# Attention over tokens in 16 equal slots: head pairs in two row halves of the array, the mask of the maxima added on VectorE

## The chip, the cores and the metric

One core of a Trainium2 chip runs the whole program: two attention blocks and two feed-forward blocks, one after the other, 16 batches each. The metric is the device time of one execution in microseconds, the median of several. Engines: TensorE (PE, its weight loads PEld), VectorE (DVE), ScalarE (ACT), GpSimd (POOL), and SyncE (SP), whose queue issues every DMA of these blocks.

## What is computed

The diff touches the third block only, the attention over tokens. For each of 16 batches of 256 tokens by 512 channels, with 32 query heads in 8 groups that share keys and values:

```python
q = q.reshape(b, LQ, G, HPG, HD).transpose(0, 2, 3, 1, 4)      # G=8, HPG=4, HD=16
k = k.reshape(b, LKV, G, HD).transpose(0, 2, 1, 3)
v = v.reshape(b, LKV, G, HD).transpose(0, 2, 1, 3)
scores = jnp.einsum('bgrqd,bgkd->bgrqk', q, k) / jnp.sqrt(jnp.float32(HD))
scores = jnp.where(causal_mask[None, None, None, :, :], -jnp.inf, scores)
scores = jnp.where(padding_mask[:, None, None, None, :], -jnp.inf, scores)
w = jax.nn.softmax(scores, axis=-1)
```

q comes from the layer-normalised x, k and v from the context; the heads' output goes through a projection, a gate and the residual.

## The kernel before

Each f32 operand of a projection or score is split into a high and a low f16 part, and three products (high·high, high·low, low·high) replace one. For the scores the three parts of 16 channels lie under one another: 48 rows for one head. `qst` and `kst` hold these stacks; they are built by writing q and k to DRAM and reading them back (SP, `stack`, L1848).

A step `b` of the block's loop works on four batches at once: scores, exponentials and values of batch b, the maxima of batch b+1, the projections of batch b+2 and the moments of batch b+3; the merge (output projection) is that of batch b-1. Every engine runs its own list in program order; semaphores tie them together.

- **Maxima** (`maximum`, L2020). 32 per batch: one of 16 head pairs j by one of two query chunks qc. `kst` is block diagonal: its two heads lie in different rows and different columns, zeros elsewhere, so one matmul of 96 rows and 512 columns gives both heads' scores. A second matmul of 512 columns adds the mask `hide` through the identity. VectorE then takes the maximum of each head (`reduce`, L2278). Two banks `ps_m` alternate.
- **Shift rows.** The maxima are transposed (`shift_rows`), negated by ScalarE (`shift_copy`) and written by a DMA as one more row of `qst` (`shift_row`, L1882), so that the scores come out with the maximum already taken off. `kst` has a row of ones there.
- **Scores** (`scores`, L2047). 16 groups k per batch: two matmuls of 98 rows and 512 columns (one for each half of a group's heads), and two of 512 columns for the mask. ScalarE's exponential reads both (128 x 1024). Two buffers `ps_s` of two banks alternate.
- **Values** (`values`, L2063): four matmuls in four column groups, f32, for the group before. Every four groups ScalarE copies the result to `od`, and SP writes it out (`values_out`).
- **Merge of batch b-1.** SP gathers sums and denominators back (`gather`, L1897: four `c_ob` and four `c_den` in turn, then it waits for VectorE's reciprocal, writes that to DRAM and reads it back spread over 128 partitions, `c_rb`). GpSimd multiplies and splits (`normalise`), adds the bias to the residual, then splits k and q of batch b+2 (`split_k`, `split_q`), from which SP builds the next stacks.
- **Order.** `MAXIMA_AT` places the 32 maxima in groups 0 to 12, up to three to a group; all projections pass through one bank `ps_x`, in groups 0 to 9.

The first attention block (`attention_over_features`, tensors `a_`) is already written in slots, with pairs of 48-row stacks in rows 0 to 47 and 64 to 111; it isn't touched, and its rows show some of what the new form will do.

Of the kernel before, what the change touches and what calls it, by code (L numbers as in the profile page):

```python
# [1688 lines left out]
def attention_over_tokens(nc, x_in, ctxT_in, x_out, mask, maskT, padding, w, gate_in, ident_in, scratch):  # L1689

# [6 lines left out]
    ROWS = 6 * HD  # L1704
    GROUPS = G * TC
    SCALE = float(HD) ** -0.5

    MAXIMA_AT = [(1, 1, 1), (1, 0, 1)] * 6 + [(1, 0, 1)] + [(0, 0, 0)] * 3
    assert sum(map(sum, MAXIMA_AT)) == PAIRS * TC
    NR = PAIRS * TC  # L1710
    stack_q, stack_k, od_dram, rec_dram = scratch

    with ExitStack() as ctx:
# [25 lines left out]
        rstd = m.sb("rstd", [P, TC], F32)  # L1739
        xn = m.sb("xn", [P, TC, N], F32)  # L1740
# [7 lines left out]
        kst = [m.sb(f"kst{i}", [P, 2, G, S], F16) for i in range(2)]  # L1748
        vt = [m.sb(f"vt{i}", [P, TC, G, 2 * HD], F32) for i in range(2)]
        pt = [m.sb(f"pt{i}", [P, 4, S], F32) for i in range(2)]  # L1750
        mx = m.sb("mx", [P, TC, H], F32)
        shift = m.sb("shift", [H, S], F16)
# [7 lines left out]
        ps_s = [m.ps(f"ps_s{i}", [P, 2, 2 * S], F32) for i in range(2)]  # L1760
        ps_m = [m.ps(f"ps_m{i}", [P, 2, S], F32) for i in range(2)]
# [3 lines left out]
        names = """consts gateld whi wsplit gated onerow zeroed biased xload cload xrld xrb  # L1765
            padf both hidden bnst ve pow xn xhi xsplit chi ctxsplit tile_ready tile_free qhi
            ql khi kl qwr kwr stack0 stack1 p1 red shiftrow p2 ex pv odev odwr obld denld rden
            recwr recld norm onhi on store turn settled""".split()
# [4 lines left out]

# [3 lines left out]
        def start(step):  # L1779
            if fixed(step) and step == 0:  # L1780
                return 12
            if fixed(step) and step >= B - 1:
                return 10 + 9 * (B - 1) - 5 + 2 * (step - B + 1)
            return 10 + 9 * step

        def tile_x(b, c):
            return (5 * b if fixed(b) and b < 2 else start(b - 2) + 1) + c

        def tile_k(b):
            return (2, 7)[b] if fixed(b) and b < 2 else start(b - 2) + 3  # L1790

        def tile_q(b, c):
            return ((3, 8)[b] if fixed(b) and b < 2 else start(b - 2) + 4) + c

        def tile_v(b):
            return 10 if fixed(b) and b == 0 else start(b - 1)

        def tile_merge(b, c):
            if fixed(b) and b >= B - 3:
                return start(b + 1) + (1 if b == B - 3 else 0) + c  # L1800
            return start(b + 1) + 6 + c

        def tile_shift(b):
            if fixed(b) and b < 2:
                return (11, start(0) + 6)[b]
            if fixed(b) and b == B - 1:
                return start(b - 1) + 3
            return start(b - 1) + 8

        def later(b, least=1):  # L1810
            return not fixed(b) or b >= least
# [7 lines left out]
        def _(sp):  # L1819
# [4 lines left out]
            def load(b):  # L1824

                if later(b):
                    sp.wait_ge(s["xn"], b)
                    sp.wait_ge(s["ctxsplit"], b)
                sp.dma_start(x_t[:], chunks(x_in, b)).then_inc(s["xload"], 16)
                sp.dma_start(c_t[:], chunks(ctxT_in, b)).then_inc(s["cload"], 16)  # L1830

            load(0)
            for t, src in ((bq, w["bq"]), (bk, w["bk"]), (ident, ident_in),
# [6 lines left out]
            for k in "kqvo":  # L1840
                sp.dma_start(wf[k][:], w[k].rearrange("(c p) n -> p c n", p=P)).then_inc(s_w[k], 16)
            sp.wait_ge(s["zeroed"], 1)
            for i in range(2):
                for e in range(2):
                    sp.dma_start(kst[i][ROWS + e:ROWS + e + 1, e], ones[:].rearrange("o (j n) -> o j n", n=S)
                                 ).then_inc(s["onerow"], 16)
# [721 lines left out]
```

## Time and profile before

| | |
|---|---|
| median of 3 runs | 3120.3 us (3108.8 to 3123.9) |
| the profiled execution | 3122.17 us, its span 3120.4 us |
| mean granted clock of TensorE | 0.911 of full speed |
| busy over the whole span: PE, DVE, ACT, POOL | 82%, 66%, 54%, 46% |
| one exponential of the block, 128 x 1024, on ScalarE (256 of them) | 1023 ns |
| the block that the diff touches | about 1558 to 2591 us of the span |

The share of busy time over the whole span mixes four blocks. The page's chain that ended last lies in the last block, which the change doesn't touch; so the block is read by itself, from its timelines. In a timeline a row gives the start, the length, the engine, the line, and in brackets the idle time before it with what ended it.

### The profile page before, as it was taken

What the parts mean: (1) busy time and instruction counts of PE and PEld (TensorE: products, weight loads), DVE (VectorE), ACT (ScalarE), POOL (GpSimd) and SP (SyncE); (2) the same over time, 40 slices, a digit from 0 to 9 for tenths busy, and PEclk for the clock granted to TensorE, in tenths of its full rate; (3) what the DMA queues carried; (4) which work ended last, traced back from release to release, by engine and by line L of the source; (5) the groups of instructions that cost most, each with busy time, mean ns of one, the idle gap of its engine ahead of it and who ended that gap; (6) DMA issues with size and microseconds to landing.
All of it is one profiled execution on the core that took longest, in us unless ns stands there. A gap on an engine that the chain in (4) does not pass through costs nothing. (4 is left out here: it accounts for less than half of the span.)

```text
span 3120.4 us, 51121 instructions
## 1 busy us (share of the span) xinstructions
PE 2549.2 (82%) x15736; PEld 1055.6 (34%) x15736; DVE 2068.1 (66%) x2663; ACT 1669.6 (54%) x2418; POOL 1421.8 (46%) x1171
## 2 busy tenths in 40 slices
PE   3899999999983139999849999999999851399998
PEld 0222222222220114444424444444444310155554
DVE  3777887877861978888665455555555406688886
ACT  1577777777772458787603334343343230266665
POOL 6557666665601325555341352342433211266664
PEclk7899999999996559999969999999999975699999
DMA  3344554545532301221141333333333224122121
GB/s 120 103 143 143 154 147 142 155 136 144 143 87 100 105 28 58 64 67 61 55 131 53 116 91 113 111 107 99 111 112 106 76 70 168 55 62 63 61 67 48
DMA packets 271768, 309.88 MB, mean 99 GB/s; under 512 B 39664, under 2 KB 182704, under 8 KB 270384
## 3 DMA queue, kind: packets, MB, share of 16 engines
q1 hardware_dynamic: 271664, 308.59, 32.4%
q8 instruction: 53, 0.87, 0.1%
q14 instruction: 51, 0.42, 0.0%
HBM read 195.70 MB, written 95.42 MB: 93 GB/s over the span
## 5 line engine op out<-in xcount | busy, mean ns | idle before, releaser
L588 DVE TENSOR_REDUCE a_mx<-a_ps_m 128x2 f32<-128x1024 f32 x512 | 620.9, 1223 | 198.4 <-PE a_ps_m L416 196.8
L506 ACT ACTIVATE a_pt<-a_ps_s 128x512 f32<-128x512 f32 x1024 | 556.5, 598 | 226.0 <-PE a_ps_s L430 222.9
L2283 DVE TENSOR_REDUCE c_mx<-c_ps_m 128x2 f32<-128x512 f32 x512 | 345.7, 689 | 222.6 <-PE c_ps_m L2031 214.9
L2186 ACT ACTIVATE c_pt<-c_ps_s 128x1024 f32<-128x1024 f32 x256 | 261.9, 1023 | 350.1 <-PE c_ps_s L2058 350.0
L430 PE MATMUL a_ps_s<-a_qst,a_kst 49*128 49x512 f16 x1024 | 267.5, 396 | 58.1 <-DMA a_qst<-a_shift 39.8
L2410 POOL TENSOR_TENSOR c_ob<-c_ob,c_rb 128x1024 f32<-128x1024 f32 x16 | 37.6, 2350 | 576.4 <-DMA c_rb<-c_recip 542.1
L440 PE MATMUL a_ps_o<-a_pt,a_vt 128*32 128x512 f32 x2048 | 281.0, 621 | 1.0 <-ACT a_od L492 0.6
L416 PE MATMUL a_ps_m<-a_kst,a_qst 48*128 48x512 f16 x1024 | 239.1, 398 | 8.3 <-DVE a_mx L588 8.2
L2029 PE MATMUL c_ps_m<-c_kst,c_qst 96*128 96x512 f16 x512 | 200.1, 391 | 39.8 <-DVE c_mx L2283 38.3
L1662 POOL TENSOR_TENSOR fint_it<-fint_g,fint_v 128x512 f32<-128x512 f32 x128 | 163.0, 1274 | 141.9 <-ACT fint_g L1503 106.1
L1282 POOL TENSOR_TENSOR fmx_it<-fmx_it,fmx_inv 128x2560 f32<-128x2560 f32 (+2 forms) x35 | 144.7, 4135 | 174.2 <-DVE fmx_inv L1220 174.2
L430 PEld LDWEIGHTS a_ps_s<-a_qst,a_kst 49*128 49x128 f16 x1024 | 72.2, 93 | 421.7 <-ACT a_pt L506 351.8
L2031 PE MATMUL c_ps_m<-c_hide,c_ident_b 128*128 128x512 bf16 x512 | 198.6, 388 | 0.0
L2071 PE MATMUL c_ps_o<-c_pt,c_vt 128*32 128x256 f32 x2048 | 165.2, 395 | 9.3 <-ACT c_pt L2186 9.0
L2055 PE MATMUL c_ps_s<-c_qst,c_kst 98*128 98x512 f16 x512 | 155.2, 384 | 3.0 <-DMA c_qst<-c_shift 3.0
L2058 PE MATMUL c_ps_s<-c_hideT,c_ident_b 128*128 128x512 bf16 x512 | 154.0, 382 | 0.0
L1981 PE MATMUL c_ps_x<-c_w_o,c_on_hl 128*128 128x512 f16 x384 | 96.4, 405 | 59.1 <-POOL c_on_hl L2372 58.3
L1092 PE MATMUL fmx_ps_u<-mx_val,fmx_xT 128*128 128x512 bf16 x512 | 132.5, 382 | 13.1 <-DVE fmx_it L1228 12.8
L1443 PE MATMUL fint_ps_g<-ternary_gate,fint_xT 128*128 128x512 bf16 x512 | 133.0, 383 | 5.5 <-ACT fint_xT L1489 4.5
L1092 PE MATMUL fmx_ps_g<-mx_gate,fmx_xT 128*128 128x512 bf16 x512 | 133.1, 383 | 1.7 <-ACT fmx_xT L1128 1.7
L1443 PE MATMUL fint_ps_u<-ternary_val,fint_xT 128*128 128x512 bf16 x512 | 133.2, 383 | 0.0
L1503 ACT ACTIVATE fint_g<-fint_gr 128x512 f32<-128x512 f32 x128 | 80.3, 628 | 88.4 <-DVE fint_gr L1579 88.4
(221 smaller groups left out, 4951.7 us busy)
## 6 DMA issues: line engine op xcount, KB each, us to landing
a_values<-a_od SPq DMA_DIRECT2D x64, 256.0 KB, 2.6
c_values<-c_od SPq DMA_DIRECT2D x64, 256.0 KB, 3.1
a_qst<-a_stack_q SPq DMA_DIRECT2D x192, 64.0 KB, 2.7
a_kst<-a_stack_k SPq DMA_DIRECT2D x192, 64.0 KB, 2.8
c_qst<-c_stack_q SPq DMA_DIRECT2D x192, 64.0 KB, 2.1
a_x_t<-x SPq DMA_DIRECT2D x16, 512.0 KB, 5.4
a_c_t<-ctx SPq DMA_DIRECT2D x16, 512.0 KB, 4.5
a_swp_q<-a_raw_q SPq DMA_DIRECT2D x64, 128.0 KB, 2.1
```

Source lines behind the costliest of these rows:

```text
L416: last = nc.tensor.matmul(ps_m[r % 2][:, e, :], qst[par][at, j, P * qc:P * qc + P], kst[par][at, j, :], start=True, stop=True)
L430: nc.tensor.matmul(ps_s[e][:], kst[par][at, j, P * mc:P * mc + P], qst[par][at, j, :], start=True, stop=True).then_inc(s["p2"], 1)
L440: last = nc.tensor.matmul(ps_o[32 * hl:32 * hl + 32, :], vt[par][:, mc, 4 * g + hl, :], pt[k % 2][:, hl, :], start=(mc == 0), stop=(mc == ...
L506: nc.scalar.activation(pt[k % 2][:, 2 * pr + e, :], ps_s[e][:], ACT.Exp, scale=SCALE).then_inc(s["ex"], 1)
L588: nc.vector.reduce_max(mx[:, qc, c, :, j % PR], ps_m[r % 2][:], axis=AX.X).then_inc(s["red"], 1)
L1092: last = nc.tensor.matmul(ps[c % 2][:], xT[par][:, k, :], w[:, k, W * c:W * c + W], start=(k == 0), stop=(k == KC - 1))
L1443: last = nc.tensor.matmul(ps[c % 2][:], xT[par][:, k, :], w[:, k, W * c:W * c + W], start=(k == 0), stop=(k == KC - 1))
L2029: nc.tensor.matmul(ps_m[r % 2][:], qst[par][0:ROWS, j, P * qc:P * qc + P], kst[par][0:ROWS, :, j // 2, :], start=True, stop=False)
L2031: nc.tensor.matmul(ps_m[r % 2][:], ident_b[:], hide[par][:, qc, :].unsqueeze(1).broadcast_to([P, 2, S]), start=False, stop=True).then_inc( ...
L2071: last = nc.tensor.matmul(ps_o[32 * j:32 * j + 32, half_:half_ + S], vt[par][:, kc, g, :], pt[k % 2][:, j, :], start=(kc == 0), stop=(kc = ...
L2186: nc.scalar.activation(pt[k % 2][:], ps_s[k % 2][:].rearrange("p e (r n) -> p (e r) n", n=S), ACT.Exp, scale=SCALE).then_inc(s["ex"], 1)
L2283: nc.vector.reduce_max(mx[:, qc, j:j + PAIRS + 1:PAIRS], ps_m[r % 2][:], axis=AX.X).then_inc(s["red"], 1)
```

## The change

The block is rewritten in the form of the first one.

1. A batch's work is 16 equal slots. Each has the scores of one group, the maxima of one head pair (both query chunks), the values of the group before, and one piece of another item from a table `ITEMS`: v in slots 0 and 1, the transposes of x in 2 and 3, k in 5, q in 6 to 9, the merge in 10, 11, 13 and 14, the shift rows in 4 and 12. `EARLY = 4`: the maxima of a batch run in slots 4 to 15 of the step before and 0 to 3 of its own, and its shift row comes in two parts, for slots 0 to 7 and 8 to 15.
2. The two heads of a pair lie in rows 0 to 48 and 64 to 112 of `qst` and `kst`; `kst` is no longer block diagonal. Scores take two matmuls of 49 rows and 512 columns in different row halves; maxima four of 48 rows and 256 columns.
3. The maxima's mask matmul is gone. VectorE adds `hide` and takes the maximum in one operation, for each head and query chunk.
4. `ps_s` is one buffer, `ps_m` two of two banks. The scores of a slot wait for the exponential of the slot before.
5. ScalarE normalises x instead of VectorE; GpSimd computes its factors. GpSimd's copy to f16 (`high`) is written with two scalar operands instead of one.
6. SP's list is put in another order, the denominators ahead of the sums; start and end are steps of the same form.

```diff
-    ROWS = 6 * HD
-    GROUPS = G * TC
+    PR = PAIRS // 2
+    ROWS = 3 * HD
+    SLOTS = G * TC
+    EARLY = 4
...
-        ps_s = [m.ps(f"ps_s{i}", [P, 2, 2 * S], F32) for i in range(2)]
-        ps_m = [m.ps(f"ps_m{i}", [P, 2, S], F32) for i in range(2)]
+        ps_s = m.ps("ps_s", [P, 2, 2 * S], F32)
+        ps_m = [m.ps(f"ps_m{i}", [P, 2, TC, S], F32) for i in range(2)]
...
-                nc.tensor.matmul(ps_m[r % 2][:], qst[par][0:ROWS, j, P * qc:P * qc + P],
-                                 kst[par][0:ROWS, :, j // 2, :], start=True, stop=False)
-                nc.tensor.matmul(ps_m[r % 2][:], ident_b[:], hide[par][:, qc, :].unsqueeze(1).broadcast_to([P, 2, S]),
-                                 start=False, stop=True).then_inc(s["p1"], 1)
...
+                until(pe, "red", PAIRS * b + j - 1)
+                for qc in range(TC):
+                    for e in range(2):
+                        at = slice(64 * e, 64 * e + ROWS)
+                        last = nc.tensor.matmul(ps_m[j % 2][:, e, qc, :], qst[par][at, j, P * qc:P * qc + P],
+                                                kst[par][at, j // 2, :], start=True, stop=True)
+                last.then_inc(s["p1"], 1)
...
+                until(pe, "ex", SLOTS * b + t)
...
+                for qc in range(TC):
+                    for e in range(2):
+                        at = ps_m[j % 2][:, e, qc, :]
+                        last = nc.vector.tensor_tensor_reduce(at, at, hide[par][:, qc, :], 1.0, HIDE, ALU.add, ALU.max,
+                                                              mx[:, qc, c, e, j % PR:j % PR + 1])
+                last.then_inc(s["red"], 1)
...
-                nc.gpsimd.tensor_scalar(dst, src, 1.0, None, ALU.mult).then_inc(s[sem], 1)
+                nc.gpsimd.tensor_scalar(dst, src, 1.0, 1.0, ALU.mult, ALU.mult).then_inc(s[sem], 1)
```

TensorE, in the loop, around the projection of k, before (numbers at names' ends are buffers):

```order
L2055 MATMUL c_ps_s1<-c_qst0,c_kst0 128x512 x2
L2058 MATMUL c_ps_s1<-c_hideT0,c_ident_b 128x512 x2
L2029 MATMUL c_ps_m0<-c_kst1,c_qst1 128x512
L2031 MATMUL c_ps_m0<-c_hide1,c_ident_b 128x512
L1981 MATMUL c_ps_x<-c_c_hl0,c_w_k 128x256 x12
L2071 MATMUL c_ps_o<-c_pt0,c_vt0 32x256 x4
L2029 MATMUL c_ps_m1<-c_kst1,c_qst1 128x512
L2031 MATMUL c_ps_m1<-c_hide1,c_ident_b 128x512
L2055 MATMUL c_ps_s0<-c_qst0,c_kst0 128x512 x2
```

and now, slot 5 and the start of slot 6:

```order
L2050 MATMUL c_ps_s<-c_qst1,c_kst1 128x512 x2
L2053 MATMUL c_ps_s<-c_hideT1,c_ident_b 128x512 x2
L2036 MATMUL c_ps_m1<-c_kst0,c_qst0 128x256 x4
L2066 MATMUL c_ps_o<-c_pt0,c_vt1 32x256 x4
L1972 MATMUL c_ps_x<-c_c_hl1,c_w_k 128x256 x12
L2050 MATMUL c_ps_s<-c_qst1,c_kst1 128x512 x2
```

The maxima stand in one place of each slot, without a mask product, and the projection comes after the values.

VectorE, in the loop, at the start of a step, before:

```order
L2283 TENSOR_REDUCE c_mx<-c_ps_m0 128x2
L2269 ISA
L2271 REGISTER_ALU
L2273 TENSOR_TENSOR c_vt1<-c_ps_x,c_bv 128x8x16 x2
L2280 REGISTER_ALU
L2283 TENSOR_REDUCE c_mx<-c_ps_m1 128x2
```

and now, the end of slot 0's maxima, the masks, and the start of slot 1's:

```order
L2236 ISA c_ps_m0,c_mx<-c_ps_m0,c_hide0 128x256
L2236 ISA c_mx 128x1
L2188 ISA
L2188 TENSOR_TENSOR c_both<-c_mk,c_pad 128x512
L2191 TENSOR_SCALAR c_hide1<-c_both 128x512
L2194 ISA
L2194 TENSOR_SCALAR c_hideT1<-c_mkT,c_padf 128x256
L2194 ISA
L2194 TENSOR_SCALAR c_hideT1<-c_mkT,c_padf 128x256
L2229 REGISTER_ALU
L2236 ISA c_ps_m1,c_mx<-c_ps_m1,c_hide0 128x256
L2236 ISA c_mx 128x1
```

One reduction of 512 columns has become two operations of 256, each followed by an instruction that only writes out one number per partition; a slot has four such pairs. The masks, which stood at the end of a step, stand in slot 0.

SP, the end of a step in the loop, before (ahead of these rows stands the shift row of the next batch):

```order
L1864 DMA c_stack_q<-c_q_hl1 64x2x256 x4
L1866 REGISTER_ALU
L1872 REGISTER_ALU
L1878 DMA c_kst1<-c_stack_k 16x4x256
L1880 DMA c_qst1<-c_stack_q 16x8x256
```

and now:

```order
L1873 DMA c_qst0<-c_stack_q 16x8x256
L1814 REGISTER_ALU
L1858 DMA c_stack_q<-c_q_hl1 64x2x256 x4
L1814 REGISTER_ALU
L1888 DMA c_values<-c_od 128x2x256
L1880 DMA c_qst1<-c_shift0 1x8x256 x2
L1825 DMA c_c_t<-ctxT 128x4x256
```

The shift row that the next step's first scores need (`c_shift0`) is now the last but one thing in SP's list of a step, behind 12 stack DMAs of batch b+2 and the write of its second q.

## Rows read from the trace of the kernel before

**Rows 1.** Windows: us, busy PE, PEld, DVE, ACT, POOL, then PEclk, DMA.

```profile
1558.00:1652.00 94.00, 43.87 (x227) 20.83 (x228) 60.94 (x85) 8.54 (x17) 32.29 (x21) 0.74 0.38 113
1981.00:2037.00 56.00, 53.15 (x375) 24.10 (x374) 31.09 (x50) 22.02 (x29) 19.95 (x14) 1.00 0.35 109
2554.00:2591.00 37.00, 8.04 (x24) 2.69 (x24) 1.94 (x3) 0.53 (x1) 9.52 (x4) 0.58 0.17 51
```

**Rows 2.** Timeline of VectorE over a step of the changed block.

```profile
1999.61 0.69 DVE L2263 TENSOR_TENSOR c_xT_hl<-c_ps_x,c_xT_hl 128x512 f16<-128x512 f32 x1 [0.47 <-ACT c_xT_hl L2149]
...
2011.20 0.55 DVE L2295 RECIPROCAL c_rden<-c_den 128x64 f32<-128x64 f32 x1 [5.78 <-DMA c_den<-c_values]
...
2026.44 0.31 DVE L2248 BATCH_NORM_AGGREGATE c_mv<-c_stats 128x2 f32<-128x6 f32 x2 [0.15 <-DVE c_stats L2244]
...
2037.30 1.29 DVE L2283 TENSOR_REDUCE c_mx<-c_ps_m 128x2 f32<-128x512 f32 x2 [0.61 <-PE c_ps_m L2031]
2038.85 0.69 DVE L2283 TENSOR_REDUCE c_mx<-c_ps_m 128x2 f32<-128x512 f32 x1 [0.26 <-PE c_ps_m L2031]
...
2045.19 0.68 DVE L2229 TENSOR_TENSOR c_both<-c_mk,c_pad 128x512 f32<-128x512 uint8 x1
...
2052.43 0.49 DVE L2273 TENSOR_TENSOR c_vt<-c_ps_x,c_bv 128x128 f32<-128x128 f32 x2 [0.55 <-PE c_ps_x L1981]
...
2055.77 0.69 DVE L2263 TENSOR_TENSOR c_xT_hl<-c_ps_x,c_xT_hl 128x512 f16<-128x512 f32 x1 [0.47 <-ACT c_xT_hl L2149]
```

**Rows 3.** Timeline of TensorE in the same step, one group's scores and the v projection.

```profile
2038.65 0.59 PE L2055 MATMUL c_ps_s<-c_qst,c_kst 98*128 98x512 f16 x2
2039.08 0.60 PE L2058 MATMUL c_ps_s<-c_hideT,c_ident_b 128*128 128x512 bf16 x2
2039.51 0.38 PE L2029 MATMUL c_ps_m<-c_kst,c_qst 96*128 96x512 f16 x1
...
2050.89 1.50 PE L1981 MATMUL c_ps_x<-c_w_v,c_c_hl 128*128 128x128 f16 x24
```

**Rows 4.** Timeline of TensorE in the first attention block.

```profile
504.79 0.39 PE L430 MATMUL a_ps_s<-a_qst,a_kst 49*128 49x512 f16 x2
505.01 0.38 PE L416 MATMUL a_ps_m<-a_kst,a_qst 48*128 48x512 f16 x2
...
530.78 0.39 PE L430 MATMUL a_ps_s<-a_qst,a_kst 49*128 49x512 f16 x2 [2.01 <-DMA a_qst<-a_shift]
```

**Rows 5.** Timeline of SP's queue in the changed block.

```profile
2001.56 0.38 SPq L1894 DMA_DIRECT2D c_values<-c_od  x1
2003.72 0.68 SPq L1904 DMA_DIRECT2D c_ob<-c_values  x1
...
2011.92 0.35 SPq L1911 DMA_DIRECT2D c_recip<-c_rden  x1
2013.40 2.46 SPq L1915 DMA_DIRECT2D c_rb<-c_recip  x4
...
2037.54 0.33 SPq L1878 DMA_DIRECT2D c_kst<-c_stack_k  x1
...
2042.61 0.43 SPq L1880 DMA_DIRECT2D c_qst<-c_stack_q  x1
...
2045.84 1.24 SPq L1885 DMA_DIRECT2D c_qst<-c_shift  x2
```

**Rows 6.** Timeline of GpSimd in the changed block.

```profile
2018.99 2.35 POOL L2410 TENSOR_TENSOR c_ob<-c_ob,c_rb 128x1024 f32<-128x1024 f32 x1 [35.44 <-DMA c_rb<-c_recip]
2021.54 2.77 POOL L2369 TENSOR_SCALAR c_on_hl<-c_ob 128x1024 f16<-128x1024 f32 x1 [0.20 <-POOL c_ob L2410]
...
2033.05 1.49 POOL L2369 TENSOR_SCALAR c_q_hl<-c_q_f 128x512 f16<-128x512 f32 x1
```

**Rows 7.** Timeline of GpSimd in the first attention block.

```profile
507.03 1.04 POOL L635 TENSOR_SCALAR a_on_hl<-a_ob 128x1024 f16<-128x1024 f32 x1 [0.20 <-POOL a_ob L692]
...
516.13 0.62 POOL L635 TENSOR_SCALAR a_q_hl<-a_turned 128x512 f16<-128x512 f32 x1 [0.28 <-POOL a_turned L681]
```

More of the change, by code:

```diff
@@ L1777, in fixed, with has, until, steps @@
             return isinstance(b, int)
[L1779 to L1811, printed above, removed]
+        def has(b):
+            return not fixed(b) or 0 <= b < B
+        def until(eng, name, count):
+            if not fixed(count) or count > 0:
+                eng.wait_ge(s[name], count)
+        def steps(eng, step):
+            for b in range(-3, 3):
+                step(b, b % 2)
+            with eng.Fori(0, (B - 6) // 2) as i:
+                step(2 * i + 3, 1)
+                step(2 * i + 4, 0)
+            for b in range(B - 3, B + 1):
+                step(b, b % 2)
+        def pair(b, t):
+            return (b + 1, t - EARLY) if t >= EARLY else (b, t + SLOTS - EARLY)
+        def nth(kind, b, c):
+            return (b if kind in "vk" else 2 * b + c) + 1
         def chunks(ap, b):
@@ L1928, in _, with step @@
-            stack(0, 1, 0, False)
-            load(2)
-            stack(1, 0, 1, False)
-            stack(1, 1, 1, False)
-            shift_row(0, 0)
-            def step(b, par, merges=True, projects=True, maxima=True, loads=True):
-                if merges:
+            def step(b, par):
+                first = fixed(b) and b == -1
+                if has(b - 2):
+                    store(b - 2)
+                if first:
+                    stack(b + 1, 1, 1 - par)
+                if has(b - 1):
@@ L1953, in _ @@
[L1953 to L1964 removed]
+                if has(b + 3) and not (fixed(b) and b == -3):
+                    load_x(b + 3)
@@ L1965, in _ @@
+                if has(b):
+                    values_out(b, 1)
+                if has(b + 2):
+                    stack(b + 2, 0, par)
+                    write_q(b + 2, 1)
+                if has(b):
+                    values_out(b, 2)
+                if has(b + 1):
+                    shift_row(b + 1, 0, 1 - par)
+                if has(b + 3) and not (fixed(b) and b == -3):
+                    load_context(b + 3)
+            steps(sp, step)
             store(B - 1)
@@ L2134, in _ @@
+            steps(pe, step)
         @block.scalar
@@ L2207, in _ @@
+            steps(act, step)
         @block.vector
@@ L2356, in _ @@
[L2356 to L2361 removed]
+                    if t in (11, 14) and has(b - 1):
+                        add_residual(b - 1, (t - 11) // 3)
+            steps(dve, step)
         @block.gpsimd
         def _(pool):
[L2365 removed]
+            pool.wait_ge(s["filled"], 1)
```

674 lines of the change are left out of this document (283 added, 391 removed).

## The prediction

> **What bounds the kernel now.** I read the windows by stage first [rows 1]: inside the changed block TensorE is busy 53.15 of 56 us at full granted clock, VectorE 31.1, GpSimd 20, ScalarE 22. Then VectorE's timeline for the length of a step: the same transposed-x subtraction starts at 1999.61 and 2055.77, so a step takes **56.2 us** [rows 2]. TensorE's own timeline shows matmuls of 512 columns end to end, 0.43 us for two [rows 3]. So the block is bound by the sum of TensorE's columns. Its start takes 94 us (1558 to 1652), the 16 steps 902 us (1652 to 2554), its end 37 us [rows 1].
>
> **TensorE after the change.** One matmul of 512 columns costs 0.43 / 2 = 0.218 us [rows 3].
> - The mask product of the maxima goes: 32 x 0.218 = 7.0 us a step.
> - Pairs in row halves: in the first block two such matmuls of 512 columns are followed 0.22 us later by the next pair [rows 4], so a pair costs what one did. Scores: 32 x 0.218 = 7.0 becomes 3.5 us. Maxima: the 7.0 us left become 16 x 4 matmuls of 256 columns. Two overlapped pairs are 0.22 us; but each needs its own weight load, and v's matmuls of 128 columns run at 1.50 / 24 = 0.063 us each [rows 3], so four loads are 0.25 us. I take 0.25, 4.0 us a step.
> - Together 13.5 us less: 53.2 becomes **39.7 us**, about 41 with the small gaps of 16 slots. Had the halves not overlapped it would be 7 us more, 47.
>
> **VectorE after the change.** Now 32 reductions of 0.69 us; then 64 fused operations of 256 columns, each with a read-out of its accumulator. The trace has neither. Bounds of one such piece p: two reductions of 512 columns take 1.29 us, one 0.69 [rows 2], so the second starts 0.60 after the first, and half the columns give at least 0.60 - 0.27 = 0.33. The read-out, one number per partition, is nearest to the small aggregations, two in 0.31 us [rows 2], so up to 0.16: 0.33 to 0.49 if it overlaps the drain of the main operation, 0.42 + 0.18 = 0.60 if both run to their ends. I take **p = 0.47**, as neighbours do overlap here. A step: 64 x 0.47 = 30; the rest of VectorE's work is 31.1 - 32 x 0.69 = 9, less the normalisation of x and its small scale, which move away: 7. Sum 37 us, below 41; VectorE is no longer far from being the bound.
>
> In the Trainium skill, "Vector Engine (DVE) Microarchitecture Reference", section 5.2, built-in and multi-program operations cost 1.04 ns a column and about 75 ns each. By that p would be an estimated 0.42 and my forecast 13 us lower.
>
> **ScalarE** does 16 exponentials of 1.02 us (the table above) and now waits in turn with TensorE for the single `ps_s`: scores 0.85 to their end, 0.1, exponential 1.02, 0.06 back, about 2.0 us a slot, 32 us a step. Only the lightest slots feel it (under 1 us a step). What hides it is maxima, values and the item; the 16 slots average 2.5 us.
>
> **The loop that I think binds.** Gone from TensorE is the cover of a chain that runs from one step's start to the next: values of the last group, `od`, SP, reciprocal, SP, GpSimd, SP's stacks, and only then in SP's list the next batch's first shift row, which slot 0's scores wait for. I sum it from slot 0's scores:
> 1. VectorE's first maxima can start at 1.1 us (scores 0.66, maxima 0.25, 0.2 to arrive). It does five slots of maxima, 20p = 9.4, three mask operations (about 0.6 each, 0.68 for the first), v 0.49, two subtractions of 0.69, the reciprocal 0.55 [rows 2]: 4.35. The reciprocal ends at **14.9**. The denominators are there before: `od` is copied by 2.7, the gather starts 2.16 after its issue, four issues of 0.68 take 2.7, and the last one lands 2 us later [rows 5], about 9.7. So the 5.78 us that VectorE waits for them now [rows 2] goes.
> 2. SP: reciprocal 0.35 plus 0.15, shift row of slots 8 to 15 1.25 (now ahead of `c_rb`), four `c_rb` 2.5, landing 2015.86 to 2018.99 = 3.1 [rows 5, 6]: 7.4, giving **22.3**.
> 3. GpSimd: from 2018.99 to the first q's copy at 2033.05 is 14.06 now [rows 6]. The copies to f16 get the first block's form: 2.77 becomes 1.04, 1.49 becomes 0.62 [rows 6, 7], k's by the same slope about 0.45 less. 14.06 - 1.73 - 0.45 - 0.87 = 11.0, giving **33.3**.
> 4. SP: q 2.6 (four issues like `c_rb`'s), values 0.5, wait for q's landing 1.1, 12 stack issues 2037.54 to 2043.04 = 5.5, second q 2.6, values 0.4, shift row 1.24 [rows 5], 0.5 between them, landing 2.0 (no row shows it alone; from 1.3 to the 3.1 of `c_rb`): 16.4. Slot 0 of the next step at **49.7, say 50 us**.
>
> This beats 41 and 37, so a full step falls from 56.2 to 50, and TensorE stands still some 6 us before each slot 0, waiting for the DMA of `c_shift`. The first block, with the same order of SP's list, has just this wait, 2.01 us [rows 4].
>
> **The sum.** Full steps (merge and projections): 13 x 50 = 650. Step 0 has no merge: its reciprocal chain is absent, 40. Step 14 has no projections but waits in slot 10 for the merge's input (26.6, then 14 us of slots): 41. Step 15 the same with fewer maxima: 38. Together 769 for 902. The start: the maxima of batch 0 no longer stand alone behind both batches' projections, but share slots with the second's; SP's list (two stacks of 5.5 us and three writes behind k and q) lets the first scores start about 83 us after the block's start instead of 94; ends 0 and 20 us earlier. The end stays at 37. 133 + 11 = 144 us less. The profiled execution took 3122.2 us, 2 us above the median, so: 3122 - 144 = **2978 us**.
>
> **Rivals.**
> - *The chain is shorter and the engines' own work binds* (2887). If landings and waits overlap better than I add them, a step is 43 us: 13 x 7 = 91 less. For it: the first block's wait is only 2 us. Against: there GpSimd rotates q and k first, so its steps are longer for other reasons; here 35 us of the chain lie behind the reciprocal, mostly issue time.
> - *Each fused operation and read-out runs to its end* (3013). p = 0.60: VectorE 38.4 + 8, still below the chain, but the chain gets 20 x 0.13 = 2.6 longer, 35 us over 13 steps. In the Trainium skill, "VectorE: DVE Perf Modes", section "The DRAIN you can't avoid", a next operation doesn't start until the pipe is empty, and its rules for authors say to minimise the count of operations rather than fuse. By that rule this is the likely case; the 0.60 between two starts against 0.69 for one speaks against it in this trace.
> - *VectorE becomes the bound and the kernel slower* (3231). A two-stream operation that reads and writes `ps_m` in place is in no row. At one column in two cycles p is 0.33 + 0.27 + 0.16 = 0.76, and with 8 us of other work and gaps 64p + 8 reaches 56.2 at p = 0.75. From there on it is a loss: at p = 0.9 a step is 65.6, steps 0 to 14 take 984, and 984 + 38 - 902 - 11 = 109 us more. At p near 0.75 nothing changes by over 16 us.
> - *The row halves don't overlap in pieces of 256 columns.* TensorE would be at 44 to 47 us, still below 50: the step doesn't do what it says and the time stays 2978.
>
> **How the numbers follow.** Forecast 0.50, shorter chain 0.13, full drain 0.20, slower 0.12, no change 0.05. The measurement can tell about 0.5%, 16 us. Faster by more: 0.83; within: 0.05; slower: 0.12. The range takes in the shorter chain and, above, p = 0.6 with the slowest landing of the shift row (13 x 4.5 = 58 over the forecast) and a start that gains nothing: 2885 to 3070; outside are 0.17.
>
> **What would show it.** A step of 50 us between two like instructions; TensorE's largest wait at slot 0, released by the DMA of `c_shift`, with two 49-row score matmuls 0.22 us apart from what follows; TensorE busy 39 to 41 us a step; GpSimd's copy at 1.04 us; the fused operation at about 0.42 us and pieces 0.47 apart. I am wrong if VectorE is busy throughout a step, if TensorE waits mostly for `c_mx`, or if slot 0 starts without a wait. A granted clock that falls after each standstill would lengthen slots 0 to 4 and with them the chain; after sparse work it is down to 0.58 [rows 1], and I count it inside the range.

## The result and the profile after

The changed kernel takes **3037.3 us** (median of 4 runs, 3028.9 to 3041.1) against 3122.1 us (3108.8 to 3132.6) for the kernel before on the same chip: a ratio of 0.973 with a 95% interval of 0.970 to 0.976, 85 us less. The forecast was 2978, with 2885 to 3070 around it. The profiled execution took 3041.1 us, its span is 3039.3 us.

The window of one full step of the changed kernel, core 0 (us, busy PE, PEld, DVE, ACT, POOL, then PEclk, DMA share, GB/s).

```profile
2067.00:2120.00 53.00, 46.33 (x378) 18.16 (x376) 34.62 (x143) 23.73 (x31) 17.25 (x16) 0.92 0.42 117
```

It answers to the step of before [rows 1]: TensorE was busy 53.15 of 56 us at the full clock, now 46.33 of 53 at 0.92. No engine is full any more. TensorE's timeline around one slot 0 shows where the rest is (start, length, engine, line, operation, and in brackets the idle time before it and what ended it).

```profile
2066.76 0.61 PE L2050 MATMUL c_ps_s<-c_qst,c_kst 49*128 49x512 f16 x2 [6.70 <-DMA c_qst<-c_shift]
2067.30 1.03 PE L2053 MATMUL c_ps_s<-c_hideT,c_ident_b 128*128 128x512 bf16 x2
...
2069.82 1.46 PE L1972 MATMUL c_ps_x<-c_w_v,c_c_hl 128*128 128x128 f16 x12
...
2072.98 0.84 PE L1972 MATMUL c_ps_x<-c_w_v,c_c_hl 128*128 128x128 f16 x12
...
2113.54 0.64 PE L2066 MATMUL c_ps_o<-c_pt,c_vt 128*32 128x256 f32 x8
2119.66 0.61 PE L2050 MATMUL c_ps_s<-c_qst,c_kst 49*128 49x512 f16 x2 [5.48 <-DMA c_qst<-c_shift]
```

Slot 0 waits for the shift row, and after the standstill the same matmuls take nearly twice as long: the mask pair 1.03 for 0.60, v's twelve 1.46 for 0.84. That is the lower of the clock's two levels, 1.2 GHz for 2.4, until about 2071; in other steps it reaches up to 6.5 us into the step.

TensorE's longest wait in the steady stretch (1650 to 2400 us; total, times, longest) is in the same place:

```profile
PE c_ps_s L2050 <- DMA c_qst<-c_shift: 81.5, 14, 7.5
```

TensorE stands 81.5 us in 14 places for the shift row's DMA. The chain behind it, in the same step: VectorE first.

```profile
2069.07 0.43 DVE L2236 CUSTOM_DVE_ANT_0 c_ps_m<-c_ps_m,c_hide 128x256 f32<-128x256 f32 x1 [7.75 <-PE c_ps_m L2036]
2069.41 0.14 DVE L2236 DVE_READ_ACCUMULATOR2_ANT c_mx<- 128x1 f32 x1
2069.41 0.47 DVE L2236 CUSTOM_DVE_ANT_0 c_ps_m<-c_ps_m,c_hide 128x256 f32<-128x256 f32 x1
...
2070.56 1.36 DVE L2188 TENSOR_TENSOR c_both<-c_mk,c_pad 128x512 f32<-128x512 uint8 x1
2071.96 2.24 DVE L2191 TENSOR_SCALAR c_hide<-c_both 128x512 bf16<-128x512 f32 x1
2074.12 0.60 DVE L2194 TENSOR_SCALAR c_hideT<-c_mkT,c_padf 128x256 bf16<-128x256 uint8 x2
...
2083.23 0.55 DVE L2249 RECIPROCAL c_rden<-c_den 128x64 f32<-128x64 f32 x1
```

The fused operations start 0.38 us apart (0.34 behind the first of four) and the read-out of the accumulator costs nothing of its own: it starts with the next operation. Then SP, in its queue's rows, and GpSimd:

```profile
2083.96 0.35 SPq L1905 DMA_DIRECT2D c_recip<-c_rden  x1
...
2086.08 2.50 SPq L1912 DMA_DIRECT2D c_rb<-c_recip  x4
...
2102.93 2.61 SPq L1858 DMA_DIRECT2D c_stack_q<-c_q_hl  x4
...
2116.52 1.46 SPq L1880 DMA_DIRECT2D c_qst<-c_shift  x2
```

```profile
2070.34 1.04 POOL L2288 TENSOR_SCALAR c_c_hl<-c_c_t 128x1024 f16<-128x1024 f32 x1 [16.59 <-DMA c_c_t<-ctxT]
2071.47 2.45 POOL L2291 TENSOR_TENSOR c_c_hl<-c_c_t,c_c_hl 128x1024 f16<-128x1024 f32 x1
2091.69 2.35 POOL L2332 TENSOR_TENSOR c_ob<-c_ob,c_rb 128x1024 f32<-128x1024 f32 x1 [17.77 <-DMA c_rb<-c_recip]
...
2101.61 1.16 POOL L2291 TENSOR_TENSOR c_q_hl<-c_q_f,c_q_hl 128x512 f16<-128x512 f32 x1
```

From slot 0 (2066.76): reciprocal done at 17.0, GpSimd starts at 24.9, its first query is split at 36.0, slot 0 again at 52.9. Over steps 1 to 13 (from the first exponential of step 1 to that of step 14) a step takes **53.6 us**; in the kernel before 57.2. From the block's first exponential to its last store it is 861.9 us for 936.5, 74.6 less. The start gives another 6: the first exponential comes at 1647.7 for 1653.8 (in the runs below it lies anywhere from 1614 to 1658, so they are compared by the step).

### The profile page after: what moved, and what is told of

It reads as the page before. It is cut to its first block and busy times, and to the rows that moved or that the text cites. A ratio compares the mean times of both kernels' runs of the same rounds, so it can differ in the third digit from the quotient of the medians.

```text
span 3039.3 us, 52698 instructions
## 1 busy us (share of the span) xinstructions
PE 2416.7 (80%) x15697; PEld 957.9 (32%) x15768; DVE 2127.4 (70%) x4149; ACT 1694.7 (56%) x2466; POOL 1346.6 (44%) x1219
## 5 line engine op out<-in xcount | busy, mean ns | idle before, releaser
L2236 DVE CUSTOM_DVE_ANT_0 c_ps_m<-c_ps_m,c_hide 128x256 f32<-128x256 f32 x1024 | 403.3, 457 | 289.7 <-PE c_ps_m L2036 277.8
L2050 PE MATMUL c_ps_s<-c_qst,c_kst 49*128 49x512 f16 x512 | 105.2, 407 | 94.9 <-DMA c_qst<-c_shift 87.6
L2053 PE MATMUL c_ps_s<-c_hideT,c_ident_b 128*128 128x512 bf16 x512 | 164.7, 405 | 0.0
L2236 DVE DVE_READ_ACCUMULATOR2_ANT c_mx<- 128x1 f32 x1024 | 144.9, 141 | 0.0
L1503 ACT ACTIVATE fint_g<-fint_gr 128x512 f32<-128x512 f32 x128 | 80.0, 626 | 87.6 <-DVE fint_gr L1579 87.6
L2288 POOL TENSOR_SCALAR c_c_hl<-c_c_t 128x1024 f16<-128x1024 f32 x16 | 17.6, 1101 | 241.4 <-DMA c_c_t<-ctxT 241.4
```

The source lines that it names most:

```text
L2053: last = nc.tensor.matmul(ps_s[:, e, :], ident_b[:], hideT[par][:, kc, :].unsqueeze(1).broadcast_to([P, 2, S]), start=False, stop=True)
L2236: last = nc.vector.tensor_tensor_reduce(at, at, hide[par][:, qc, :], 1.0, HIDE, ALU.add, ALU.max, mx[:, qc, c, e, j % PR:j % PR + 1])
```

## The experiments

All ratios are against the kernel before, timed on the same chip. Where nothing else is said the kernel is the changed one with one edit.

### The copy's form undone, and the copy's form alone

```diff
-                nc.gpsimd.tensor_scalar(dst, src, 1.0, 1.0, ALU.mult, ALU.mult).then_inc(s[sem], 1)
+                nc.gpsimd.tensor_scalar(dst, src, 1.0, None, ALU.mult).then_inc(s[sem], 1)
```

> Changed kernel, with GpSimd's rounding copy back in the form of the kernel before (one multiplication by 1.0 in place of two). Chain theory: the copies of the queries and of the merged values stand on the chain (reciprocal, SyncE, GpSimd, SyncE), and each costs 1.73 and 0.87 us more in the old form, about 3 us a step: 13 x 3.05 = 40 us more, near 3077. Rival (GpSimd is not on the path; PE or VectorE set the step): within 10 us of 3037, while the rows of the copies lengthen all the same.

Measured: 3105.9 us, ratio 0.997 (0.994 to 0.9998). Step 58.3 us. The page's row of the wait, with its total of 119.7 us for 87.6 in the changed kernel, and one of GpSimd's copies:

```profile
L2050 PE MATMUL c_ps_s<-c_qst,c_kst 49*128 49x512 f16 x512 | 107.7, 417 | 127.0 <-DMA c_qst<-c_shift 119.7
```

```profile
2065.35 2.77 POOL L2288 TENSOR_SCALAR c_on_hl<-c_ob 128x1024 f16<-128x1024 f32 x1 [0.20 <-POOL c_ob L2332]
```

GpSimd is busy a third of a step, yet 3.05 us of its work cost 4.7 us a step. Its copies are on the chain. All the rest of the change, mask, row halves, slots and SP's order together, gains almost nothing with the old copies; a full step is even 1.1 us longer than the 57.2 of the kernel before, and what is gained lies in the start and in the first and last steps. Row halves and slots were not undone each by itself, so what either is worth stays open. The converse, the kernel before with only this line in its new form:

> The kernel before, with one edit: GpSimd's rounding copy in its new form (two multiplications by 1.0). The copies get shorter as in the changed kernel: 2.77 to 1.04, 1.49 to 0.62, 0.85 to 0.40. If the copies alone make the gain (the changed kernel with the old copies lost nearly all of it): 13 steps of 3 to 4.7 us, 3050 to 3075 us. Rival (in the kernel before PE has 53.15 us of work in a step of 56, so a shorter chain finds PE right behind it, and the gain needs both the short copies and the lighter PE): 1 to 2 us a step, 3090 to 3110 us.

Measured: 3089.8 us, ratio 0.992 (0.990 to 0.993); step 55.4 us. Its window of one step:

```profile
1982.00:2037.00 55.00, 53.26 (x376) 24.26 (x374) 29.29 (x50) 22.19 (x28) 16.16 (x13) 1.00 0.36 111
```

There the copies alone bring some 25 us and meet TensorE's 53.3 us. So the copies alone give 25 us, the rest alone 7 to 9, both together 85: one shortens the chain, the other TensorE's list, and each is worth little while the other holds the step. The rest of the change does more than lighten TensorE: its order of SP's list also lengthens the chain, as the run with the early shift row shows below.

### More work for TensorE

```diff
-                for qc in range(TC):
+                for _ in range(2):
+                    for qc in range(TC):
```

> Changed kernel, with each head pair's four matmuls of the maxima issued twice, into the same place: PE has 16 x 0.32 = 5 us more a step and nothing else changes. Chain theory: PE's last work of a step ends 5.5 us ahead of the next slot 0 and takes the 5 us up; only slots 0 to 4, which stand ahead of the reciprocal, can pass some on (at most 5 x 0.32 = 1.6 us): 0 to 20 us more, 3037 to 3057. Rival (PE's work sets the step): 5 us a step and more, 75 us more in all, near 3112. With it the standstill ahead of slot 0 should shrink to nearly nothing, so the clock's dip at slot 0 may go too, which would give 1 us back.

Measured: 3030.9 us, ratio 0.973 (0.968 to 0.979), the changed kernel's own. Step 53.9 us. TensorE's waits from 1664 to 2365 us:

```profile
PE c_ps_s L2051 <- DMA c_qst<-c_shift: 50.1, 14, 5.3
PE c_ps_x L1998 <- DVE c_vt L2221: 2.7, 4, 1.6
```

The wait for the shift row fell from 81.5 to 50.1 us and the one for `c_vt` from 13.1 to 2.7, so some 3 of the 5 us a step went into standing time; the higher clock, 0.95 for 0.92 in a window of one step, gave back most of the rest. TensorE does not set the step.

### The shift row ahead of the second stack

```diff
                     values_out(b, 1)
+                if has(b + 1):
+                    shift_row(b + 1, 0, 1 - par)
                 if has(b + 2):
                     stack(b + 2, 0, par)
                     write_q(b + 2, 1)
                 if has(b):
                     values_out(b, 2)
-                if has(b + 1):
-                    shift_row(b + 1, 0, 1 - par)
```

> Changed kernel, with one SyncE move: the shift row that the next step's slot 0 waits for is issued right behind values_out(b, 1), ahead of stack(b + 2, 0), write_q(b + 2, 1) and values_out(b, 2). Chain theory (SP's order and GpSimd's split of the queries hold the next slot 0): in the changed kernel the row is issued at 2116.52, and the issues that it now passes begin at 2105.72, so the row goes out some 10 us earlier; the standstill of 5 to 7 us ahead of slot 0 goes, slot 0 runs at the full clock, and the step falls from 53.6 to 45 to 48 us, the end of PE's own work plus what is left of the chain: 13 x 6 to 8 us, 2935 to 2960 us in all. Rival (PE or VectorE set the step and the wait is only what is left over): within 10 us of 3037.

Measured: 2989.7 us, ratio 0.959 (0.953 to 0.964); step 50.3 us. The order of SP's queue alone gives some 45 us (0.973 to 0.959). It is less than expected, and TensorE's waits over four steps (1972 to 2172) say why:

```profile
PE c_ps_x L1972 <- POOL c_on_hl L2291: 9.9, 4, 3.7
PE c_ps_x L1998 <- DVE c_vt L2220: 3.0, 2, 1.6
PE c_ps_s L2050 <- DMA c_qst<-c_shift: 2.2, 2, 1.8
```

The standstill ahead of slot 0 is gone; the same chain (reciprocal, SP, GpSimd) now meets TensorE in slot 10, where the merge waits for `c_on_hl`. The clock is 0.97. The order of SP's list changed one thing more: the context comes later, GpSimd's split of it starts 3.7 us or more behind VectorE's masks, and these take 1.7 us in every step, in their old place, for 3.5 to 4.3 in the changed kernel.

### The masks out of GpSimd's way, first place

```diff
-                    if t == 0 and has(b + 1):
-                        masks(b + 1, 1 - par)
...
+                    if t == 3 and has(b + 1):
+                        masks(b + 1, 1 - par)
```

> Changed kernel, with VectorE's masks(b + 1) moved from slot 0 to slot 3, out of the time in which GpSimd splits the context (2070.34 to 2075.6 in the step at 2067). Contention theory: the two mask operations, 1.36 and 2.24 us there against 0.68 and 0.43 in the kernel before, get shorter by 2 us or more in sum, the reciprocal of slot 4 and with it the whole chain to the next slot 0 come 2 us earlier: 13 x 2 = 26 us less, near 3010. Rival (the mask operations cost the same wherever they stand, or something else takes up the 2 us): within 8 us of 3037, and the rows of the masks stay at 3.6 us.

Measured: 3052.5 us, ratio 0.979 (0.973 to 0.985), no faster than the changed kernel and if anything slower; step 54.4. The operations did get short, as VectorE's timeline shows:

```profile
2024.59 0.69 DVE L2188 TENSOR_TENSOR c_both<-c_mk,c_pad 128x512 f32<-128x512 uint8 x1 [0.24 <-DVE c_xT_hl L2211]
2025.32 0.43 DVE L2191 TENSOR_SCALAR c_hide<-c_both 128x512 bf16<-128x512 f32 x1
2025.66 0.61 DVE L2194 TENSOR_SCALAR c_hideT<-c_mkT,c_padf 128x256 bf16<-128x256 uint8 x2
```

but from the first exponential to the reciprocal it is 15.5 us on average for 14.8 (steps 1 to 13). The likely reading, which no run separates, is that the masks lay beside TensorE's slow first matmuls in slot 0, while in slot 3 nothing lies beside them and the reciprocal of slot 4 stands behind them. The contention was real; that its 2 us were on the path was wrong.

### The mask of the maxima back on TensorE

```diff
+                    for e in range(2):
+                        nc.tensor.matmul(ps_m[j % 2][:, e, qc, :], ident_b[:], hide[par][:, qc, :],
+                                         start=True, stop=False)
...
-                                                kst[par][at, j // 2, :], start=True, stop=True)
+                                                kst[par][at, j // 2, :], start=False, stop=True)
...
-                        last = nc.vector.tensor_tensor_reduce(at, at, hide[par][:, qc, :], 1.0, HIDE, ALU.add, ALU.max,
-                                                              mx[:, qc, c, e, j % PR:j % PR + 1])
+                nc.vector.reduce_max(mx[:, :, c, :, j % PR], ps_m[j % 2][:].rearrange("p e q n -> p q e n"),
+                                     axis=AX.X).then_inc(s["red"], 1)
```

> Changed kernel, with the mask of the maxima back on TensorE: ahead of each head pair's four score matmuls four mask matmuls (identity times hide, 128 x 256 each) open the sum, and VectorE takes one plain maximum over the 1024 columns in place of four operations that add and take the maximum. All else (slots, row halves, copies, queues) stays. PE has 16 x 4 x 0.11 = 7 us more a step; VectorE 16 x (1.53 - 1.3) = 4 us less. Chain theory (the step is the chain reciprocal, SyncE, GpSimd, SyncE, which this does not touch): PE's last work ended 5.5 us ahead of the next slot 0, so it takes up 5.5 of the 7 us, and slots 0 to 4 pass on up to 2 us: 1 to 3 us a step, 3050 to 3080 us. Rival 1 (PE sets the step): 7 us a step and more, near 3130. Rival 2 (VectorE's four operations set the pace of a slot): the step shortens and the time falls below 3030.

Measured: 3068.0 us, ratio 0.984 (0.980 to 0.988); step 55.9, 1 to 3 us over the changed kernel as the chain theory had it, and VectorE's work is 7 us a step less without any gain. Two windows and the row between them; the first window lies within steps that nothing disturbed, the second holds a standstill of 2.44 us:

```profile
1844.00:1898.00 54.00, 54.00 (x440) 23.65 (x438) 27.57 (x31) 23.95 (x31) 16.91 (x16) 1.00 0.42 115
1898.00:1959.00 61.00, 58.56 (x462) 24.85 (x460) 27.48 (x33) 25.35 (x33) 16.93 (x16) 0.97 0.35 103
```

```profile
1903.12 0.39 PE L2055 MATMUL c_ps_s<-c_qst,c_kst 49*128 49x512 f16 x2 [2.44 <-issue]
```

Undisturbed steps take 54.5 us with TensorE busy all through; eight steps in the middle of the block take 55.6 to 58.5 (the last section has more on this). With the shift row early as well:

> The run with the shift row moved ahead (2990 us, 50.3 us a step), with the mask of the maxima back on TensorE as four mask matmuls ahead of each pair's scores, and one plain maximum on VectorE. In the changed kernel with its own SyncE order that cost 31 us, and the undisturbed steps took 54.4 us with PE busy all through. If those 54.4 us are PE's own work, the earlier shift row brings nothing here: 54.4 to 56 us a step, 3045 to 3070 us, and moving the mask to VectorE is worth 4 to 5 us a step once the chain is out of the way, twice what it is worth in the changed kernel. Rival (chain still counts with the mask on TensorE): 51 to 53 us a step, 3005 to 3030 us.

Measured: 3040.8 us, ratio 0.977 (0.972 to 0.982); step 55.5, again 54.5 where undisturbed. The shift row, worth 3.3 us a step with the mask on VectorE, is worth 0.4 here. So the operation in the title is worth 2.2 us a step (some 31 to 36 us) in the changed kernel and 5.1 (some 51 to 57) once the chain is out of the way, 4.2 of it against the undisturbed steps. That somewhat overstates it: in TensorE's rows a masked half of a head pair takes 0.53 us, so the pair 1.06 for 0.32, where the mask product of before cost 0.44 a pair. The added matmuls take all rows of the array, between others that take half of them, and each such change costs some 0.1 us here (see the account of the prediction below).

```profile
2068.96 0.38 PE L2037 MATMUL c_ps_m<-c_hide,c_ident_b 128*128 128x256 bf16 x2
...
2069.49 0.39 PE L2037 MATMUL c_ps_m<-c_hide,c_ident_b 128*128 128x256 bf16 x2
```

### The same chain, further up

SP's first half stack moved into the wait ahead of the gather, the second `write_q` behind the gather, the shift row ahead of `write_k`:

```diff
+                late = not fixed(b) or b >= 0
...
                     values_out(b - 1, 3)
+                if has(b + 1) and late:
+                    stack(b + 1, 0, 1 - par)
+                if has(b - 1):
                     gather(b - 1)
+                if has(b + 1) and late:
+                    write_q(b + 1, 1)
...
+                if has(b + 1) and late:
+                    shift_row(b + 1, 0, 1 - par)
```

> Changed kernel, with SyncE's order changed further than the shift row alone: the twelve loads of the first half stack fill SyncE's wait ahead of the gather (they follow values_out(b - 1, 3)), write_q(b + 1, 1) follows the gather, and the shift row of the next slot 0 goes out ahead of write_k and write_q(b + 2, 0). With the shift row alone moved the step is 50.2 us; PE waits there 2.7 us a step in slot 10 for the normalised values, and the row still goes out only after write_q(b + 2, 0). Chain theory: both waits hang on the reciprocal, which hangs on the gather; the gather comes some 8 us earlier, the reciprocal finds its data waiting in slot 4, the wait in slot 10 goes: the step falls to 46 to 48 us, PE's own work: 2925 to 2960 us. Rival (PE's work at 50 us is already the bound, and the waits would be made up elsewhere): within 8 us of 2990.

Measured: 2989.2 us, ratio 0.960 (0.958 to 0.961), no better than the shift row alone; step 49.7. The wait in slot 10 had gone (0.6 us in four steps), but another had come (2008 to 2208 us):

```profile
PE c_ps_x L2006 <- DVE c_vt L2228: 10.8, 4, 3.2
```

At the full clock slot 0 no longer hides the masks, which in most steps run beside GpSimd's split again (4.3 us from the first to the last, about 2 in the other steps); `keep_v` stands behind them and the transposes of x behind that. After this wait TensorE is at the lower clock for 3.4 to 6.9 us of each step. The reciprocals one slot earlier:

> As the run with the gather moved ahead, and VectorE takes the reciprocals in slot 3 in place of slot 4. If the chain from the reciprocal still touches the path there (a wait of PE in slot 10), up to 2 us a step less than that run, some 25 us. If its data are not there by slot 3, VectorE waits for them ahead of slot 4's maxima and PE behind it: up to 3 us a step more. If PE's own work already sets the step: within 5 us of that run.

Measured: 2991.3 us, ratio 0.961 (0.959 to 0.963), step 50.0: nothing. Then the masks away from GpSimd's split, in slots 6 and 7, on top of the early gather:

```diff
-                    if t == 0 and has(b + 1):
-                        masks(b + 1, 1 - par)
+                    if t == 6 and has(b + 2):
+                        masks(b + 2, par)
+                    if t == 7 and has(b + 1):
+                        masks_T(b + 1, 1 - par)
```

> The run with the gather moved ahead, with one further edit: VectorE's masks are made in two parts in slots 6 and 7 (the one for the maxima two blocks ahead, the transposed one for the scores one block ahead), where GpSimd has nothing to do, in place of slot 0, where its split of the context runs beside them. With the gather early the steps were 48.4 and 50.8 us by turns, the mask operations took up to 4 us in place of 1.9, PE stood 2.7 us a step ahead of the x transposes for VectorE's keep_v, which is queued behind the masks, and the clock was 0.93 to 0.96. Contention theory: the mask operations go back to 0.69, 0.43 and 0.61 us, keep_v comes in time, PE loses neither the 2.7 us nor the clock: 46.5 to 48 us a step, 2945 to 2970 us. Rival (PE's work with its clock sets 50 us, whatever stands in slot 0): within 8 us of 2990.

Measured: 2996.0 us, ratio 0.962 (0.959 to 0.966), step 51.2: a miss again, though every mask operation was back at 0.69, 0.43 and 0.61 us and the stretch from first exponential to reciprocal fell to 13.2 us. The `c_vt` wait had gone, and slot 10's was back: 13.7 us in four steps. SP's queue tells why:

```profile
2086.72 2.48 SPq L1900 DMA_DIRECT2D c_ob<-c_values  x4
2089.54 2.58 SPq L1858 DMA_DIRECT2D c_stack_q<-c_q_hl  x4
...
2093.17 0.37 SPq L1905 DMA_DIRECT2D c_recip<-c_rden  x1
```

The reciprocal was ready at 2090.0 and its write stood until 2093.2 behind the query writes that the early gather had brought there. What VectorE had gained was lost at SP. The same addition to TensorE as before, now on this kernel:

> The run with masks in slots 6 and 7, with each head pair's four matmuls of the maxima issued twice, the same addition of 16 x 0.32 = 5 us a step that cost nothing in the changed kernel (3031 us against 3037). Theory: with the SyncE chain gone PE sets the step, so the same addition now shows in full: 4 to 5 us a step, 55 to 70 us more than the run without it. Rival (something else still bounds the step at 47 to 50 us): under 2 us a step, below 25 us more.

Measured: 3037.4 us, ratio 0.975 (0.971 to 0.978), step 53.9: 41 us and 2.7 us a step more, where it had cost nothing before. The number lies between the two theories, and the trace favours the rival: 17 of the 35 us are standstills of 4.0 to 4.6 us ahead of every second slot 0 in the middle of the block, with nothing that the profile shows to wait for (the last section has more on this), and TensorE still waits 1.7 to 4.3 us for `c_on_hl` in slot 10. So TensorE is near the path, but not yet the bound. The last run moves `write_q` and `load_x` behind the spread of the reciprocals:

```diff
                     gather(b - 1)
-                if has(b + 1) and late:
-                    write_q(b + 1, 1)
-                if has(b + 3) and not (fixed(b) and b == -3):
-                    load_x(b + 3)
...
                     spread(b - 1)
+                if has(b + 1) and late:
+                    write_q(b + 1, 1)
```

> The run with masks in slots 6 and 7, with SyncE's write_q(b + 1, 1) and load_x(b + 3) moved from between the gather and the write of the reciprocals to behind the spread of the reciprocals. There the gather went out 9.5 us behind slot 0 and the reciprocal was taken at 15.1, but its write went out only at 18.8, behind four writes of the queries (2.6 us) and the load of x, and PE stood 3.4 us a step in slot 10 for the normalised values. Theory (what is left of the same chain): the write goes out 3 us earlier, PE's wait in slot 10 goes, and the step falls from 51 to 47 to 48.5 us: 13 x 2.5 to 4 = 30 to 50 us less, 2945 to 2965 us. Rival (some other part of SyncE's queue or the clock takes it up again, as in the two runs before): 2980 to 3000 us.

Measured: **2932.1 us** (median of 5, 2927.3 to 2938.0), ratio 0.943 (0.941 to 0.945); step **45.9**. Its queue in the same place, TensorE's waits over 200 us, and a window:

```profile
2054.61 2.47 SPq L1900 DMA_DIRECT2D c_ob<-c_values  x4
2059.37 0.35 SPq L1905 DMA_DIRECT2D c_recip<-c_rden  x1
...
2061.70 2.52 SPq L1912 DMA_DIRECT2D c_rb<-c_recip  x4
```

```profile
PE c_ps_x L2007 <- DVE c_vt L2232: 2.0, 2, 1.0
PE c_ps_m L2045 <- DVE c_mx L2248: 1.8, 4, 0.7
...
PE c_ps_x L1981 <- POOL c_on_hl L2305: 0.8, 2, 0.5
```

```profile
2058.00:2106.00 48.00, 47.49 (x407) 19.16 (x406) 35.26 (x156) 25.17 (x33) 16.98 (x16) 1.00 0.46 130
```

TensorE is busy 47.5 of 48 us at the full clock, and 46.6 of 48 on average over four such windows. Its own list now sets the step as far as its waits tell; no run added work to this version to test it. It takes some 93 to 105 us less than the changed kernel (by the ratios and by the medians).

## Why the prediction came out as it did

The direction, the mechanism and the place were right: not TensorE, not VectorE, but the chain reciprocal, SP, GpSimd, SP, shift row. Doubling the maxima on TensorE and lightening VectorE changed nothing for the better; moving the shift row in SP's list gave some 45 us. The time was 59 us above the forecast (63 by the profiled execution, from which the forecast was counted), because a **full step was taken at 50 us and took 53.6**: 13 x 3.6 = 47 us of the miss. Step 0 (40, measured 42.9) and steps 14 and 15 (79; 86.2 to the last exponential) are 10 more, the start 5 (6 us less, not 11). By the steps of the sum:

- *TensorE's work, 39.7 to 41 us.* Too low. It is near 45 us, as the last kernel shows (45.9 a step with almost no waits). The maxima of a pair take 0.32 us for the 0.25 taken, and score and mask pairs 0.32 and 0.54 for 0.22 and 0.44. The row halves do overlap, but the 0.22 was read where one pair in row halves follows another [rows 4]. In the changed kernel's slots the pair stands before matmuls that take all rows. At the full clock a slot's rows are:

```profile
2073.76 0.39 PE L2050 MATMUL c_ps_s<-c_qst,c_kst 49*128 49x512 f16 x2
2074.08 0.60 PE L2053 MATMUL c_ps_s<-c_hideT,c_ident_b 128*128 128x512 bf16 x2
2074.62 0.39 PE L2036 MATMUL c_ps_m<-c_kst,c_qst 48*128 48x256 f16 x4
2074.94 0.64 PE L2066 MATMUL c_ps_o<-c_pt,c_vt 128*32 128x256 f32 x8
```

  The trace of the kernel before had this price one row further on: behind the pair at 505.01 [rows 4] the next matmul takes all rows, and it starts 0.32 us later and not 0.22:

```profile
505.33 0.82 PE L358 MATMUL a_ps_x<-a_c_hl,a_w_k 128*128 128x512 f16 x3
```

  The three differences are 0.27 us a slot, 4.3 us a step, which brings 39.7 to 44.0. Under the chain this cost nothing.
- *VectorE's piece p = 0.47.* Too high: 0.38, inside the bounds but under the chosen value. The full drain (0.60) and VectorE as bound (0.75) are both out. The Trainium skill's 0.42 ("Vector Engine (DVE) Microarchitecture Reference", section 5.2) was nearer, and the rule that the rival took from the Trainium skill's "VectorE: DVE Perf Modes", "The DRAIN you can't avoid", does not hold in these rows: a main operation of 0.47 us is followed by the next after 0.38. The same section of the Trainium skill says that a next operation which is not held starts earlier, and that agrees.
- *Chain, part 1: reciprocal done at 14.9.* Measured 17.0. Three terms were wrong. The first maxima started at 2.3 and not 1.1, since slot 0 ran at the lower clock after its standstill, which the forecast had only as a doubt within the range. The masks took 4.1 us for 1.9, since GpSimd's split of the context ran beside them. And p gave back 20 x 0.09 = 1.8. The remainder, 0.4, is put down to waits between the slots. That this part misses by only 2.1 us is in part luck: the p that was taken too high hid half of what the other two terms left out.
- *Part 2, SP, 7.4: 7.9. Part 3, GpSimd, 11.0: 11.1. Part 4, SP, 16.4: 16.9.* Each good to half a microsecond in this step (in part 3 the row at 2033.05 is the copy of q's second half, not of the first; it starts where the first half's split ends, so the sum holds), and the copies' price in GpSimd's own rows was exact: 2.77 to 1.04, 1.49 to 0.62, 0.85 to 0.41. What it is worth was not seen: 3.05 us counted, 4.7 measured. The other 1.6 us lie ahead of the reciprocal: with the old copies it starts 16.5 us behind the first exponential for 14.8. Slots 0 and 1 are no slower there. But GpSimd's longer copy lies beside the masks, which take 4.6 us on average for 4.0, TensorE waits longer for `c_vt` (21.6 us in all for 13.1), and in nine of twelve steps its clock falls a second time, somewhere between 8.5 and 15.8 us behind the first exponential. The window of such a stretch, and the same place in a step of the changed kernel:

```profile
2046.20:2049.60 3.40, 3.40 (x19) 0.84 (x19) 2.52 (x12) 1.62 (x2) 0.00 (x0) 0.51 0.54 171
2077.80:2081.20 3.40, 3.40 (x34) 1.17 (x32) 3.02 (x12) 2.42 (x4) 0.00 (x0) 1.00 0.57 182
```

  The average of all steps is 0.7 above the step read here.
- *The sum counts the shorter copies and the lighter TensorE together and does not say what either is worth alone.* The runs show that each needs the other: with the old copies the rest gives 0.3%, in the old kernel the copies give 0.8%, together 2.7%.

The chain was counted from slot 0's scores as if its length did not depend on the standstill it causes. It does depend on it, by the lower clock after it: 2.3 us to the first maxima for 1.1. Nor does a link taken out of the chain shorten the step by as much: the early shift row took some 10 us off SP's list but the step fell by 3.3, since the reciprocal's own data and slot 10 hung on the same chain.

## What to carry to other kernels

When one engine gets lighter, write down the next loop that closes from one step to the next, through queues and DMA issues, and look first at the order of the issuing queue: here moving DMAs in SP's list, and the masks with them, was worth some 100 us without taking away any work. An edit that shortens a chain and one that lightens an engine should be timed apart and together; either alone may look worthless. And after each such move the next waiter has to be named from the trace, since the early gather and the masks in slots 6 and 7 only changed which wait ended last.

## What the runs showed of the hardware

- **A standstill costs twice.** After the 4.8 to 7.5 us without work ahead of slot 0 TensorE's matmuls ran at 1.2 GHz until 3.5 to 6.5 us into the step (the mask pair 1.03 us for 0.60). How far it reached did not follow the length of the standstill: after 6.7 us it ended at 4.5, after 5.5 us at 6.2, in the second slot. The granted clock is the third number from the end:

```profile
2066.70:2070.00 3.30, 3.24 (x18) 0.76 (x19) 0.93 (x5) 1.07 (x2) 0.00 (x0) 0.50 0.83 234
2123.00:2126.00 3.00, 3.00 (x20) 1.28 (x17) 2.96 (x6) 0.81 (x2) 2.92 (x2) 0.52 0.26 90
```

- **A change of the array's form costs TensorE some 0.1 us.** At the full clock two 48- or 49-row matmuls of 512 columns in two row halves are followed after 0.23 us by another such pair (462 places in the first block), after 0.31 to 0.32 by a matmul of all rows. A mask pair of all rows is followed after 0.43 us by others of all columns and 96 rows (190 places before), after 0.54 by the row halves (221 places after). A single mask product is followed after 0.22 us by 128 columns, after 0.31 by the values' groups of 32. Why is left open.
- **A fused add-and-maximum from and to PSUM** of 128 x 256 costs 0.38 us from start to start (0.34 behind the first of four), with its accumulator's read-out (0.14 us) wholly beneath the next one.
- **VectorE's mask operations and GpSimd's split slow each other.** `c_both` took 1.36 for 0.68 us, `c_hide` 2.24 for 0.43, and GpSimd's subtraction 2.45 for 2.13; with the old copies `c_hideT` took 3.3 for 0.61. The fused operations, which read PSUM, took between 0.406 and 0.471 us in all their 1024 rows, whatever GpSimd did. In the Trainium skill, "SBUF — State Buffer", section "SBUF: two separate sides", the two engines share one port pair, which is locked for a whole instruction by an operation of VectorE in a two-port mode or with two SBUF inputs (the latter only against one of GpSimd's that reads SBUF), or by one of GpSimd's. These rows agree: the operations that stretched read SBUF alone, and the 2.24 us end 0.3 us after GpSimd's subtraction does.
- **GpSimd's `tensor_scalar` with a second scalar operand is faster than with one**: 1.04 for 2.77 us at 128 x 1024, 0.62 for 1.49 at 128 x 512. Why is left open.
- **A standstill without a releaser, once in two steps.** In the three versions whose steps hold about 440 matmuls and in which TensorE does not wait for the shift row (the mask on TensorE, twice, and the last doubling of the maxima), it stood 1.7 to 4.6 us ahead of every second slot 0 in the middle of the block, and the profile shows nothing that it waited for. The loop's body is two steps, so this is where it turns. A full TensorE alone does not bring it out: in the fastest version, at 376 matmuls a step and busy 46.6 of 48 us, it never stands over 0.4 us ahead of a slot 0 of the loop. What makes the difference was not tried.
